# Edge sums in groups of 1024 and windows of 128 nodes, with the key/query product and the group tables in stage one

**Profile.** The page is one execution under the profiler, slowest core; times in us unless marked ns, Lnnn a source line. Parts: engine busy times, 40 slices in busy tenths (PEclk is TensorE's granted clock), DMA queues, the critical chain, the costliest instruction groups (busy, mean ns, idle before and its releaser), DMA issues. The chain is left out here.

```text
span 1653.6 us, 26296 instructions
## 1 busy us (share of the span) xinstructions
PE 1336.9 (81%) x7655; PEld 1144.4 (69%) x7655; DVE 584.1 (35%) x1737; ACT 309.0 (19%) x820; POOL 739.7 (45%) x729
## 2 busy tenths in 40 slices
PE   3967988589796978888726999999967645999986
PEld 3755778568585776767714998999955534888874
DVE  5542433412213131311483333333335663221214
ACT  2500010020211102020302332333311312122111
POOL 2064443257666666750022555555523012555543
PEclk9956665579596978878556999999977656999995
DMA  3232127123323332320204888887744113666658
GB/s 101 87 102 67 52 73 235 33 70 106 92 87 93 89 97 83 105 74 17 78 0 151 262 260 279 294 261 250 250 125 97 47 31 96 207 207 215 209 161 232
DMA packets 141724, 222.23 MB, mean 134 GB/s; under 512 B 18410, under 2 KB 90502, under 8 KB 141659
## 3 DMA queue, kind: packets, MB, share of 16 engines
q1 hardware_dynamic: 108779, 137.10, 26.6%
q0 software_dynamic: 32880, 84.30, 17.3%
HBM read 189.32 MB, written 37.55 MB: 137 GB/s over the span
## 5 line engine op out<-in xcount | busy, mean ns | idle before, releaser
L589 POOL DMA_INDIRECT graph_rows<-scaled_nodes,src_idx x391 | 385.2, 985 | 351.0 <-DVEq L702 160.8
L940 PE MATMUL graph_psum<-graph_hot,graph_rows 128*128 128x64 f32 x1568 | 247.9, 338 | 45.5 <-DVE graph_hot L690 44.8
L940 PEld LDWEIGHTS graph_psum<-graph_hot,graph_rows 128*128 128x128 f32 x1568 | 245.3, 252 | 50.6 <-issue 50.6
L1463 PE MATMUL graph_experts_psum<-graph_experts_xT,graph_experts_w1s 128*128 128x128 f32 x1360 | 168.4, 278 | 4.2 <-DMA graph_experts_w1s<-in_gnn_w 3.9
L1463 PEld LDWEIGHTS graph_experts_psum<-graph_experts_xT,graph_experts_w1s 128*128 128x128 f32 x1360 | 160.4, 194 | 6.2 <-DVE graph_experts_xT L1381 3.6
L1473 PE MATMUL graph_experts_psum<-graph_experts_w2s,graph_experts_hidden 128*128 128x256 f32 x672 | 159.0, 380 | 0.5 <-ACT graph_experts_hidden L1431 0.5
L698 DVE TENSOR_TENSOR accT<-accT,graph_psum 128x128 f32 x98 | 28.3, 289 | 364.4 <-PE graph_psum L940 354.7
L1355 POOL DMA_INDIRECT graph_pairs<-graph_experts_y,graph_experts_y_idx x84 | 85.5, 1018 | 125.6 <-DVE graph_experts_x_idx L1385 91.2
L1431 ACT ACTIVATE graph_experts_hidden<-graph_experts_psum,graph_experts_b1T 128x128 f32<-128x128 f32 x340 | 96.9, 368 | 222.3 <-PE graph_experts_psum L1463 221.9
L1473 PEld LDWEIGHTS graph_experts_psum<-graph_experts_w2s,graph_experts_hidden 128*128 128x128 f32 x672 | 121.3, 191 | 13.6 <-issue 0.6
L1347 POOL DMA_INDIRECT graph_experts_x<-graph_tokens,graph_experts_x_idx x90 | 91.0, 1011 | 58.3 <-DVE graph_experts_x_idx L1385 32.1
(11 more groups left out here) (461 smaller groups left out, 1630.9 us busy)
## 6 DMA issues: line engine op xcount, KB each, us to landing
graph_experts_w1s<-in_gnn_w SPq DMA_DIRECT2D x64, 512.0 KB, 4.6
graph_experts_w2s<-in_gnn_w SPq DMA_DIRECT2D x64, 512.0 KB, 5.1
dense_experts_w1s<-in_ffn_W SPq DMA_DIRECT2D x29, 512.0 KB
dense_experts_w2s<-in_ffn_W SPq DMA_DIRECT2D x29, 512.0 KB, 3.9
graph_rows<-scaled_nodes,src_idx POOLq DMA_INDIRECT x391, 2.8
graph_pairs<-graph_blank SPq DMA_DIRECT2D x1, 5600.0 KB
graph_combine_y<-graph_pairs SPq DMA_DIRECT2D x5, 1120.0 KB
dense_combine_y<-dense_pairs SPq DMA_DIRECT2D x5, 1120.0 KB
```

Of the source, the lines that this page charges most:

```text
L589: nc.gpsimd.indirect_dma_start(out=rows[:, GC * n + c, :], out_offset=None, in_=a.h_dram[:, :], in_offset=bass.IndirectOffsetOnAxis(ap=a.s ...
L940: done = nc.tensor.matmul(seg[n][:, c * W:(c + 1) * W], rows[:, GC * (g % RING) + e, c * 128:(c + 1) * 128], hot[n][:, e, :], start=e == 0 ...
L1463: done = nc.tensor.matmul(up_ps[v][:, j * W * B:(j + 1) * W * B], w1s[:, n, c, j * 128:(j + 1) * 128], xT[:, v, c, :], start=c == 0, stop= ...
```

**Old kernel.**

| | before |
|---|---|
| median of the timed runs | 1651.88 us |
| profiled execution: its own time / its span | 1655.61 us / 1653.6 us |
| TensorE matmul busy | 1336.9 us (81%) |
| TensorE weight load busy | 1144.4 us (69%) |
| VectorE busy | 584.1 us (35%) |
| ScalarE busy | 309.0 us (19%) |
| GpSimd busy | 739.7 us (45%) |
| mean granted TensorE clock, share of full | 0.794 |
| stage two, first gather to last tile turned | about 88 to 815 us |

**Task.**

```python
xn = _layernorm(x, axis=-1)
x = x + gnn(xn, ..., src, dst) + mix(xn[None], ...)[0]
x = x + ffn(_layernorm(x, axis=-1)[None], ...)[0]

# gnn, first part
h = feats * rsqrt(deg_out)[:, None]
m = segment_sum(h[src], dst, num_segments=n) * rsqrt(deg_in)[:, None]
x = (m @ W_gc + b_gc) + (feats @ W_res + b_res)
# mix
xm = layernorm(x, ln1_g, ln1_b) @ Wx + bx            # 8 heads of 32
q = softmax(xm @ Wq, axis=-1); k = softmax(xm @ Wk, axis=-2); v = xm @ Wv
fx = (q @ (k^T @ v)) @ Wo + bo + x
out = gelu(layernorm(fx, ln2_g, ln2_b) @ W1 + b1) @ W2 + b2 + fx
```

**Modification.**

- Edge groups of 1024 edges instead of 512, windows of 128 nodes instead of 64, two groups to a batch instead of four; there are again 25 batches of 16 gathers.
- The folded key/query weights are 64 more columns of W_gc, so that one product per node tile makes both; the loads and the folding that this needs move to the start of stage one, on ScalarE's queue. Stage two's own product goes away.
- The tables of the groups (first node, windows, turned destinations) are made in stage one.
- In stage two the attention state is made ahead of batch 0; the mixer's groups start after batch 3 (before: 4), and batch 24 comes after the mixer's end.
- The degrees are broadcast by one matmul of ones per four tiles, against rows that VectorE spreads (before: two small matmuls per tile); the biases are added later; the blank store comes first, the mixer's weights after it.

```diff
-GE = 512
+GE = 1024
-W = 64
-GB = 4
+W = 128
+GB = 2
...
-        h_out = sb("h_out", [T, NT, D])
-        w_gc = sb("w_gc", [128, DC, D])
+        h_out = sb("h_out", [T, NT, D + 2 * HR])
+        w_gc = sb("w_gc", [128, DC, D + 2 * HR])
...
+                def fold_weights():
+                    dve.wait_ge(s["wx_copied"], 1)
+                    dve.wait_ge(s["folded"], 1)
+                    for c in range(DC):
+                        nc.vector.tensor_scalar(w_gc[:, c, D:D + 2 * HR], wqk_ps[:, c * 64:(c + 1) * 64], a.cols[:, 2 + c:3 + c], None, ALU.mult)
+                    nc.vector.tensor_copy(wqk[:], wqk_ps.rearrange("p (c n) -> p c n", c=DC)).then_inc(s["fold_kept"], 1)
...
+                def queries_and_keys():
+
+                    then(nc.vector.tensor_tensor(square[:], rstd[:], rstd[:], ALU.mult))
+                    nc.vector.tensor_tensor(square[:], square[:], moments[:, :, 1], ALU.mult).then_inc(s["square"], 1)
+                    dve.wait_ge(s["root2"], 1)
+                    then(nc.vector.reciprocal(a.rstd2[:], square[:]))
+                    dve.wait_ge(s["h_ready"], 2 * U * (NG - GS))
+                    then(nc.vector.tensor_tensor(a.qk[:], h_out[:, :, D:D + 2 * HR], a.rstd2[:].unsqueeze(2).broadcast_to([T, NT, 2 * HR]), ALU.mult))
+                    then(nc.vector.tensor_tensor(a.qk[:], a.qk[:], bqk[:].unsqueeze(1).broadcast_to([T, NT, 2 * HR]), ALU.add))
...
+                group_ranges()
+
                 dve.wait_ge(s["hot_free"], batches)
                 nc.vector.tensor_scalar(degree[:], hist, 1.0, None, ALU.max).then_inc(s["degree"], 1)
...
+                group_tables()
+                queries_and_keys()
...
+                def spread_row(m):
+
+                    t0, t1 = tiles4[m]
+                    if m >= 2:
+                        dve.wait_ge(s["bc_ready"], m - 1)
+                    for half, wide_by in ((0, LO), (1, T - LO)):
+                        shape = [LO, t1 - t0, wide_by]
+                        of_tile = degree[:].rearrange("p (i a) -> p a i", a=2)[:, half, t0:t1]
+                        nc.vector.tensor_tensor(spread_rows[m % 2][:, 0:t1 - t0, half * LO:half * LO + wide_by],
+                                                r.ident[0:LO, 0:wide_by].unsqueeze(1).broadcast_to(shape),
+                                                of_tile.unsqueeze(2).broadcast_to(shape), ALU.mult).then_inc(s["rows_spread"], 1)
...
-                        for i in range(t0, t1):
-                            for half, wide_by in ((0, LO), (1, T - LO)):
-                                at = (i - t0) * T + half * LO
-                                done = nc.tensor.matmul(bc_ps[m % 2][:, at:at + wide_by], degree[:, 2 * i + half:2 * i + half + 1].broadcast_to([LO, 128]),
-                                                        r.ident[0:LO, 0:wide_by], start=True, stop=True)
+                        pe.wait_ge(s["rows_spread"], 2 * m + 2)
+                        done = nc.tensor.matmul(bc_ps[m % 2][:, 0:(t1 - t0) * T], ones_lo, spread_rows[m % 2][:, 0:t1 - t0, :].rearrange("p i t -> p (i t)"),
+                                                start=True, stop=True)
...
-                tables()
-                for g in range(NG):
-                    attention_inputs(g)
                 key_maximum()
-                pe.wait_ge(s["tabled"], 2)
+                attention_state()
                 segments(0)
-                attention_state()
-                segments(1)
-                own_nodes((0, 1, 2))
+                own_nodes(range(len(tiles4)))
                 for n in range(0, 7):
                     count_halves(n)
-                segments(2)
-                own_nodes((3, 4, 5, 6))
+                segments(1)
                 for n in range(7, 14):
                     count_halves(n)
                 spread_degrees()
-                segments(3)
+                segments(2)
                 broadcast_degrees()
                 pe.wait_ge(s["xres_kept"], 2 * len(tiles4))
                 turn_q_of(0)
-                segments(4)
+                segments(3)
                 attention(0)
...
+                segments(BATCHES - 1)
                 pe.wait_ge(s["all_added"], 1)
```

More of the change, by code:

```diff
@@ L186, in prepare @@
              " rs_ready stats moments root inverse xn_ready xnT_turned xnT_kept hw_ready hw_kept h_scaled h_ready h_stored blockdiag"
-             " wx_turned wx_copied folded fold_kept bias_folded square root2 passed" + "".join(f" x_in{g}" for g in range(NG)))
+             " wx_turned wx_copied folded fold_kept bias_folded bias_kept square root2 dst_float dst_turned reached tabled"
+             + "".join(f" x_in{g}" for g in range(NG)))
     with phase(nc, "prepare", names) as k:
@@ L190, in prepare @@
         x_in = [s[f"x_in{g}"] for g in range(NG)]
-        src_n = sb("src_n", [EG, GE], I32)
-        src_f = sb("src_f", [EG, GE])
+        src_n, dst_n = sb("src_n", [EG, GE], I32), sb("dst_n", [EG, GE], I32)
+        src_f, dst_f = sb("src_f", [EG, GE]), sb("dst_f", [EG, GE])
+        reach, line = sb("reach", [EG, 8]), sb("line", [1, GB * BATCHES])
+        run = [sb(f"run{v}", [1, BATCHES]) for v in range(2)]
+        windows = sb("windows", [1, BATCHES])
         ids, hi_b, lo_b = sb("ids", [TE, EC]), sb("hi_b", [TE, EC], BF16), sb("lo_b", [TE, EC], BF16)
@@ L204, in prepare @@
         rs_out = sb("rs_out", [T, NT])
-        h_out = sb("h_out", [T, NT, D])
-        w_gc = sb("w_gc", [128, DC, D])
+        h_out = sb("h_out", [T, NT, D + 2 * HR])
+        w_gc = sb("w_gc", [128, DC, D + 2 * HR])
+        bqk = sb("bqk", [T, 2 * HR])
         src_ps = k.banks[0][:, 0:EC]
         turn_x = [k.banks[u // 2][:, (u % 2) * 256:(u % 2) * 256 + DC * T] for u in range(U)]
-        hw_ps = [k.banks[3 + u // 2][0:T, (u % 2) * 256:(u % 2) * 256 + D] for u in range(U)]
-        spread = k.banks[6][0:T, 0:NT]
+        hw_ps = [k.banks[3 + n][0:T, 0:D + 2 * HR] for n in range(4)]
+        cols_ps, wxt_ps, wqk_ps, bqk_ps = k.banks[3][:, 0:22], k.banks[4], k.banks[5][:, 0:DC * 2 * HR], k.banks[6][0:T, 0:2 * HR]
+        spread = k.banks[7][0:T, 64:64 + NT]
         hist = k.banks[7][0:LO, 0:HI]
+        dst_ps = k.banks[0][:, 0:EC]
+        base_ps, line_ps, nw_ps = k.banks[1][:, 0:EG], k.banks[1][0:1, 128:128 + EG], k.banks[1][0:1, 256:256 + EG]
         batches = EC // HB
@@ L232, in _ @@
                 load_x(1)
-                load(w_gc[:], d["gnn_W_gc"].rearrange("(c p) n -> p c n", p=128), s["gc_in"])
+                load(w_gc[:, :, 0:D], d["gnn_W_gc"].rearrange("(c p) n -> p c n", p=128), s["gc_in"])
                 load_x(2)
@@ L236, in _ @@
                 load_x(4)
[L237 to L248, removed]
+                edges(dst_n, d["dst"], s["dst_in"])
                 for q in range(128 // DH):
@@ new lines, in fold_bias, with group_ranges @@
+                def fold_bias():
+                    dve.wait_ge(s["bias_folded"], 1)
+                    nc.vector.tensor_copy(bqk[:], bqk_ps).then_inc(s["bias_kept"], 1)
+                def group_ranges():
+                    nc.vector.memset(line[:], 1.0)
+                    nc.vector.memset(reach[:], 4096.0)
+                    dve.wait_ge(s["dst_in"], 32)
+                    then(nc.vector.tensor_copy(dst_f[:], dst_n[:]))
+                    dve.sem_inc(s["dst_float"], 1)
+                    nc.vector.tensor_reduce(reach[:, 0:1], dst_f[:, 0:TAIL], AX, ALU.min)
+                    nc.vector.tensor_reduce(reach[0:EF, 1:2], dst_f[0:EF, TAIL:GE], AX, ALU.min)
+                    then(nc.vector.tensor_reduce(reach[:, 2:3], dst_f[:], AX, ALU.max))
+                    then(nc.vector.tensor_tensor(reach[:, 0:1], reach[:, 0:1], reach[:, 1:2], ALU.min))
+                    then(nc.vector.tensor_tensor(reach[:, 3:4], reach[:, 2:3], reach[:, 0:1], ALU.subtract))
+                    then(nc.vector.tensor_scalar(reach[:, 4:5], reach[:, 3:4], 1.0 / W, -(W - 1) / (2.0 * W), ALU.mult, ALU.add))
+                    nc.vector.tensor_scalar(reach[:, 4:5], reach[:, 4:5], MAGIC, MAGIC - 1.0, ALU.add, ALU.subtract).then_inc(s["reached"], 1)
@@ new lines, in group_tables @@
+                def group_tables():
+                    dve.wait_ge(s["dst_turned"], 1)
+                    nc.vector.tensor_copy(a.dst_t[:].rearrange("p c g -> p (c g)"), dst_ps)
+                    dve.wait_ge(s["tabled"], 1)
+                    nc.vector.tensor_copy(a.base_bc[:], base_ps)
+                    nc.vector.tensor_copy(a.base_i[:], line_ps)
+                    then(nc.vector.tensor_copy(line[:, 0:EG], nw_ps))
+                    then(nc.vector.tensor_reduce(windows[:], line[:].rearrange("p (b k) -> p b k", k=GB), AX, ALU.max))
+                    now = windows
+                    for n, reach_by in enumerate((1, 2, 4, 8, 16)):
+                        new = run[n % 2]
+                        nc.vector.tensor_copy(new[:, 0:reach_by], now[:, 0:reach_by])
```

(162 more changed lines are left out.)

91 lines of the change are left out of this document (28 added, 63 removed).

**Predicted.** TensorE was taken to set stage two's pace, with waits for a chain through VectorE; the terms summed to -21 us by bounds, plus some -10 us for the clock, giving 1620 us, 1590 to 1645 in 8 of 10 cases.

**After the run.** Run time went down by 4.0%.

The kernel takes 1586.63 us after the change (median of 4 runs, 1582.43 to 1589.57) against 1653.51 us before (median of 4 runs too): a ratio of 0.9596, 95% interval 0.9564 to 0.9628, so 67 us faster.

The account below looks back on a forecast made before the run.

Parts of the forecast that it names:

- Wider edge sums: Stage two's 1568 edge-sum matmuls: doubling columns to 128 costs about 10 ns each, 10 to 20 us in all, +15 summed.
- a clock held up longer: TensorE's clock: fewer idle stretches early should hold it up longer, some -10 us.
- The first equality table: First table of each edge-sum batch: grows from 480 ns to 1.3 us; TensorE waits in about half the batches, +10 us.
- The additions: Additions of the edge sums in stage two: fewer of them give 3 us back.
- The head of stage two: Start of stage two: the key/query product leaves, -21 us, and the group tables, some -5 us.
- Broadcast and biases: Stage two: degree broadcast becomes seven wide matmuls bound by VectorE at about 15 us, -16 us; biases leave, -7 us.
- Stage one: Joined product, weight folding, ranges and tail chain in stage one: it grows by 6 us in all.
- The rival: Edge-sum matmuls: columns not hiding under the weight load cost about 110 us, giving 1730 us; slower had chance 0.06.

**Why the prediction was right in direction and too small.**

**The main cause.** The kernel became 67 us faster mainly because its edge-sum matmuls now stream 128 columns, and with these TensorE's clock rose from half to full within the batches that begin at half clock, while with 64 columns it stayed at half to their end. With nothing but the streamed columns set back to 64, the new kernel took 1634.3 us instead of 1586.6 us, and the batch after an idle stretch of 6.9 us took 13.91 us instead of 8.83 us.

**Wider edge sums: the step that failed.** The prediction took the two paces at full and half clock for fixed shares, spoke of the little there is at half clock, added about 10 ns a matmul for the wider stream, and came to +10 to +20 us (+15 in its sum). Measured: -44 us (247.9 to 203.5 us busy). One half of the step held: 128 columns hide under the weight load, 7.32 us a batch against 7.27 us at full clock (0.8 ns a matmul, not 10), and about as many matmuls in a slice of 2 us at half clock. The other half was wrong: in this kernel the clock that a batch got depended on the columns it streamed. Nor was there little at half clock: ten of the 24 full batches, 139 of the 248 us, ran at 0.50 to their last matmul with TensorE shown as busy all the while, and that was the thing to ask about. The prediction did give 10 us for a clock held up longer, but for another reason (fewer idle stretches) and at about a quarter of the size.

The Trainium skill, TensorE: Matmul & The Clock Gate (What's actually happening), says that "the default state is throttled, and activity releases the throttle". The traces agree only in part. With 128 columns the clock rose while TensorE was busy; but 13.91 us of unbroken busy time with 64 columns ended at 0.50 as it had begun. So did a longer stretch of the kernel before, from 247.1 to 282.6 us: one batch and the 100 broadcast instructions, 35 us without a gap at 0.50. A TensorE shown as busy in the profile was not enough here.

**The first equality table.** The first table of a batch, on which TensorE can wait, grew from 480 to 1283 ns, as estimated. TensorE's waits for the tables in stage two went from 44.8 to 49.9 us, +5 us where +10 was taken. In the later rounds the wait of a batch grew from 5.7 to 6.5 us, by the 0.8 us that the table grew; the early waits changed with the order. The additions' busy time on VectorE fell from 28.3 to 20.7 us, where 3 us were taken.

**The head of stage two.** Predicted -26 us for the key/query product and the group tables that leave it. From the start of stage two to the end of the attention state with one batch of edge sums, the kernel before needed until 165.7 us (78.0 us), the kernel after 35.2 us without the batch; with the batch and its additions (16.1 us before) taken off, that is 27 us less. This step held.

**Broadcast and biases.** Predicted -16 us for the degree broadcast and -7 us for the biases that are added later. From the end of one batch to the start of the next around them: 261.0 to 300.1 us before, 222.2 to 249.8 us after, so -11.5 us for both. TensorE's timeline of the kernel before:

```profile
260.97 21.59 PE L972 MATMUL graph_psum<-ident,graph_degree 63*128 63x63 f32 x100
298.09 1.23 PE L979 MATMUL graph_psum<-ident,graph_qs 125*33 125x125 f32 x5 [15.53 <-DVE graph_qs L743]
```

and of the kernel after:

```profile
226.45 3.70 PE L1002 MATMUL graph_psum<-graph_spread_rows,ones 63*128 63x500 f32 x4 [4.26 <-DVE graph_spread_rows L766]
230.52 3.76 PE L1002 MATMUL graph_psum<-graph_spread_rows,ones 63*128 63x500 f32 x4 [0.36 <-DVE graph_spread_rows L766]
234.55 4.40 PE L1002 MATMUL graph_psum<-graph_spread_rows,ones 63*128 63x500 f32 x6 [0.27 <-DVE graph_spread_rows L766]
247.27 1.22 PE L1009 MATMUL graph_psum<-ident,graph_qs 125*33 125x125 f32 x5 [8.31 <-DVE graph_qs L798]
```

The biases gave what was forecast: the idle stretch behind the broadcast went from 15.5 to 8.3 us. The broadcast term was mis-sized, 4.8 us for 16: it took 21.6 us before and takes 16.8 us now, its first wait included. The 15.9 and 15.7 us that the prediction added are the busy times of two shapes that alternate and overlap; together the 100 instructions took 21.6 us. That VectorE alone would set the new pace did not hold either: behind the first wait TensorE is busy for 11.9 of 12.5 us.

**Stage one.** For the joined product, the folding and the tables that move into it the prediction took +6 us; measured +15.3 us, and +18.7 us with the old group sizes (the new sizes give 3.4 us back here). TensorE's timeline shows where. Of the kernel before:

```profile
42.02 5.79 PE L445 MATMUL prepare_psum<-prepare_w_gc,xnT 128*125 128x256 f32 x20
...
70.33 0.39 PE L460 MATMUL prepare_psum<-prepare_degree,shift 63*125 63x25 f32 x2
```

and of the kernel after:

```profile
48.87 6.37 PE L505 MATMUL prepare_psum<-prepare_w_gc,xnT 128*125 128x320 f32 x20
...
81.76 0.40 PE L565 MATMUL prepare_psum<-prepare_degree,shift 63*125 63x25 f32 x2 [1.74 <-DVE prepare_degree L410]
```

The first product with W_gc begins 6.9 us later, behind the folding of the weights, which now stands between the counts on TensorE and VectorE; this is the largest part, and how much each of its waits costs was not tried alone. The wider product has 28.5 us busy for 23.6 us, +4.9 us, as forecast. The group ranges stand ahead of the out-degree, on which all stored rows wait; VectorE's timeline of the kernel after:

```profile
77.65 0.67 DVE L337 CAST prepare_dst_f<-prepare_dst_n 49x1024 f32<-49x1024 int32 x1
...
81.44 0.14 DVE L345 TENSOR_SCALAR prepare_reach<-prepare_reach 49x1 f32<-49x1 f32 x1
81.52 0.19 DVE L410 TENSOR_SCALAR prepare_degree<-prepare_psum 63x50 f32<-63x50 f32 x1
```

They take 3.9 us of VectorE, but only the last 1.7 us of it show as waiting of TensorE, which has transposes to do until then. The tail between the last product and stage two is 9.7 us instead of 7.9 us, since tables and queries run one after the other there.

**The rival.** The prediction's other case was that the columns would not hide under the load and the kernel take 1730 us. A full-clock batch only 0.05 us longer (7.32 for 7.27 us) shows that they do hide.

In all: +15.3 in stage one, -84.6 in stage two (edge sums -44, table waits +5, head -27, broadcast and biases -11.5, and the rest, about 7 us, not followed up one by one; part of it is matmuls that now run at full clock more often, as the own-node product, 20.3 us busy instead of 24.9 us), -3.6 us behind, which no part of the change touches and which lies within what that part varies by (826 to 833 us in the five traces).

**What to carry to other kernels.**

Here the weight load set the pace of matmuls with few columns, so wider ones cost next to nothing, and in a kernel that idles now and then they were worth far more than nothing. Look in the timeline for bursts of equal work that come in two durations with a ratio near two, and ask why the clock stayed at half through all of the longer ones; in this kernel a busy TensorE was no sign that the clock would come back. And busy times of two shapes that alternate on one engine must not be added; take the stretch from the timeline.

**What the runs showed of the hardware.**

- 64 matmuls of 128x64 in f32 with their weight loads ran 13.91 us at a granted clock of 0.50 with no gap, again and again and in three kernels (before, after with 64 columns, after with the old groups); with 128 columns the batches that began at 0.50 took 8.8 to 10.2 us in two kernels (after, and before with the new group sizes).
- At full clock 64 and 128 columns gave 7.27 and 7.32 us a batch, with weight loads busy all the time.
- After about 2 us of idle time a batch that began at full clock fell to half on the way with 64 columns (11.94 us) and kept full clock with 128 (7.41 us).
- A source list of 50,000 integers loaded as 49 rows of 1024 was ready for conversion 7.5 us sooner than as 98 rows of 512 (9.8 and 17.3 us), but the first VectorE conversion of it, 49x1024, took 3.7 to 4.1 us, while one of the same shape later in the stage took 0.67 us. In all three kernels that have it, it ended at 13.9 us, whether it began at 9.8, 10.0 or 10.2 us, and GpSimd's clearing of a large tile (accT), which ran beside it, ended at 13.3 us. So it looks held up by that clearing; no run moved the clearing to show it.
